# Setup loads in order of need, weight turns moved into the first stretch, and step tables of their own for the first and last stretch

**Trace summary.** One profiled execution on the slowest core, in us unless ns is written; L12 is line 12 of the kernel. 1 busy time (PEld: TensorE's weight loads), 2 busy tenths in 40 slices (PEclk: granted clock), 3 DMA queues, 4 the chain that ended last, 5 costly groups with the idle time before them and its releaser, 6 DMA issues.

```text
span 3399.5 us, 61759 instructions
## 1 busy us (share of the span) xinstructions
PE 3241.9 (95%) x19412; PEld 2164.5 (64%) x19412; DVE 2449.9 (72%) x11696; ACT 2043.0 (60%) x6688; POOL 188.3 (6%) x312
## 2 busy tenths in 40 slices
PE   5868999999999999999999999999999999999989
PEld 4655676665667666566766656676665667666555
DVE  1587777777877777787777778777777877777632
ACT  2665666657576665756666575666657566665523
POOL 1000000000000000000000000000000000000000
PEclk6988999999999999999999999999999999999999
DMA  6000101001010100101010010101001010100000
GB/s 211 16 25 27 35 23 35 12 18 37 15 35 23 35 12 18 37 15 35 23 35 12 18 37 15 35 23 35 12 18 37 15 35 23 35 11 12 26 5 7
DMA packets 102867, 96.34 MB, mean 28 GB/s; under 512 B 17378, under 2 KB 97102, under 8 KB 102030
## 3 DMA queue, kind: packets, MB, share of 16 engines
q1 hardware_dynamic: 102542, 92.40, 8.7%
HBM read 75.39 MB, written 16.97 MB: 27 GB/s over the span
## 4 chain that ended last, share of the span: by engine, by line
PE 84%; ACT 6%; DVE 5%; issue 3%; SPq 2%; POOL 0%; DVEq 0%; POOLq 0%; ACTq 0%
PE bank L1042 23%; PE bank L1057 11%; PE bank L971 10%; PE bank L893 7%; PE bank L985 7%; PE bank L853 6%; PE bank L870 4%; PE score L840 4%; PE bank L910 3%; PE bank L994 2%; ACT kM L1217 1%; PE bank L876 1%; ACT prob L1174 1%; PE bank L1004 1%; PE bank L1018 1%
## 5 line engine op out<-in xcount | busy, mean ns | idle before, releaser
L1174 ACT ACTIVATE prob<-score,neg_max 128x128 f32<-128x128 f32 x2048 | 657.2, 383 | 233.3 <-DVE neg_max L1370 125.9
L1183 ACT ACTIVATE probT<-bank 128x512 f32<-128x512 f32 x512 | 310.6, 607 | 452.1 <-PE bank L853 451.0
L971 PE MATMUL bank<-hB,w_m 128*128 128x512 f32 x1024 | 457.1, 592 | 0.0
L1387 DVE SCALAR_TENSOR_TENSOR prob<-left,prob 128x128 f32<-128x128 f32 x1024 | 244.7, 294 | 175.7 <-ACT prob L1174 171.6
L1042 PE MATMUL bank<-xnb,w_e 128*128 128x512 f32 x768 | 362.7, 594 | 0.0
L1042 PE MATMUL bank<-hB,w_e 128*128 128x512 f32 x768 | 361.2, 593 | 0.0
L1057 PE MATMUL bank<-w_e,hidden 128*128 128x256 f32 x1536 | 359.7, 379 | 0.4 <-ACT hB L1153 0.4
L853 PE MATMUL bank<-ident,prob 128*128 128x128 f32 x2048 | 316.9, 278 | 36.7 <-ACT probT L1183 15.5
L853 PEld LDWEIGHTS bank<-ident,prob 128*128 128x128 f32 x2048 | 240.8, 142 | 166.8 <-issue 121.9
L971 PEld LDWEIGHTS bank<-hB,w_m 128*128 128x128 f32 x1024 | 186.1, 190 | 194.6 <-issue 169.3
L1268 ACT ACTIVATE z<-bank,vectors 128x128 f32<-128x128 f32 x896 | 261.9, 403 | 78.6 <-PE bank L1042 57.5
(11 more groups left out here) (200 smaller groups left out, 5263.9 us busy)
## 6 DMA issues: line engine op xcount, KB each, us to landing
gate_a<-gates SPq DMA_DIRECT2D x128, 128.0 KB, 3.2
ctx_a<-in_ctx SPq DMA_DIRECT2D x64, 128.0 KB, 2.1
ctxT_kept<-ctxT SPq DMA_DIRECT2D x64, 128.0 KB, 2.2
gate_b<-gates SPq DMA_DIRECT2D x16, 512.0 KB, 4.5
ctx_b<-in_ctx SPq DMA_DIRECT2D x16, 512.0 KB, 5.8
ctxT_b<-ctxT_kept SPq DMA_DIRECT2D x16, 512.0 KB, 6.5
out<-z SPq DMA_DIRECT2D x64, 128.0 KB, 1.7
x_late<-in_x SPq DMA_DIRECT2D x40, 128.0 KB, 3.0
```

What stands on the lines that cost most here:

```text
L971: last = mm(ps[:, :], w_m1[:, kk, c0:c0 + P], hB[:, kk, :], start=kk == 0, stop=kk == KC - 1)
L1174: last = f_(prob[:, q, j, :], score[:, q, j, :], ACT.Exp, scale=float(D) ** -0.5, bias=neg_max[:, q, j:j + 1], **kw)
L1183: f_(probT[:, quarter_of(k), :, :].rearrange("p j n -> p (j n)"), ps[:, :], ACT.Copy).then_inc(d, 1)
L1387: last = v.scalar_tensor_tensor(prob[:, q, j, :], left[:, j, :], GONE, prob[:, q, j, :], ALU.is_equal, ALU.mult, accum_out=p_sum[:, u % 2, ...
```

**Starting point.**

| | before |
|---|---|
| time, median of 3 | 3402.76 us (3402.07 to 3407.01) |
| profiled execution: time / span | 3401.33 us / 3399.5 us |
| TensorE busy | 3241.9 us, 95% |
| VectorE busy | 2449.9 us, 72% |
| ScalarE busy | 2043.0 us, 60% |
| chain that ended last | TensorE 84%, ScalarE 6%, VectorE 5%, issue 3%, DMA issue 2% |
| first two of 40 slices (85 us each), TensorE busy in tenths | 5, 8 |
| granted TensorE clock there, in tenths | 6, 9 |

**Computes.**

```python
m = silu(mod) @ w_ada + b_ada                     # shift, scale, gate: 9 x 256 for each sequence
x = x + self_attn(ln(x) * (1 + sc1) + sh1) * g1
x = x + topk_cross_attn(ln(x) * (1 + sc2) + sh2, ctx) * g2
x = x + swiglu(ln(x) * (1 + sc3) + sh3) * g3
nx = layer_norm(x, gamma, beta)
evidence = softmax((nx @ Wq) @ (bank @ Wk).T / 16) @ (bank @ Wv)
combined = concat(nx, evidence, anchor)
routed = sum_e softmax(combined @ router_W + router_b)[e] * (silu(combined @ e_w1[e] + e_b1) @ e_w2[e] + e_b2)
g = sigmoid(silu(combined @ gate_w1 + gate_b1) @ gate_w2 + gate_b2)
out = x + g * (routed @ out_w + out_b)
```

**Patch.**

- SyncE issues the setup loads in another order: `cond`, `w_ada`, `b_ada` first, then what the bias rows and the first batch use; the weights that are only folded follow; `load_rest` issues the weights of stage B during the first stretch.
- `go` is gone. Engines enter when all four have signalled `s_ready`; TensorE also waits for the main weights of stage A.
- `turn_w`, `query` and `turn_e2` (transposes of weights and one product) move from `SETUP` to `FOLDS`, so that there are 29 folds in place of 19. `e2T` shrinks to two slots.
- The halving of `w_g2` and `b_m1` moves from VectorE's setup to ScalarE's fold `evidence_gate`.
- `FIRST` and `LAST` are tables of each engine's own for the first and last stretch.
- Some early tiles change places in memory, and the two later buffers for `x` are laid out apart.

```diff
-N_SMALL, N_FOLD, N_EVIDENCE, N_ANCHOR, N_MAIN_A, N_MAIN_B = 22, 5, 3, 5, 5, 7
+N_SMALL, N_FOLD, N_EVIDENCE, N_ANCHOR, N_MAIN_A, N_MAIN_B = 16, 5, 3, 6, 5, 9
...
-SETUP = (
-    [("cond", 0)] + [("turn_w", i) for i in range(3)] + [("turn_e2", i) for i in range(EC // 2)]
-    + [("query", 0), ("e_b2", 0)] + [("ada", i) for i in range(3)] + [("gates", i) for i in range(2)]
+SETUP = [("cond", 0)] + [("ada", i) for i in range(3)] + [("e_b2", 0)] + [("gates", i) for i in range(2)]
+
+FOLDS = (
+    [("turn_w", i) for i in range(3)] + [("query", 0)]
+    + [("evidence", i) for i in range(2 * E)] + [("evidence_gate", 0), ("evidence_router", 0)]
+    + [("anchor", i) for i in range(4)] + [("anchor_router", 0)]
+    + [(name, i) for i in range(EC // 2) for name in ("turn_e2", "e2_out")]
 )
-
-FOLDS = (
-    [("anchor", i) for i in range(4)] + [("anchor_router", 0)]
-    + [("evidence", i) for i in range(2 * E)] + [("evidence_gate", 0), ("evidence_router", 0)]
-    + [("e2_out", i) for i in range(EC // 2)]
-)
+ANCHORED = FOLDS.index(("anchor_router", 0))
...
+FIRST = {
+    "pe": """
+        fold.0 fold.1 turn_x.-1 q1k1.-1 scores.0 fold.2 fold.3 v.-1 turn.0 scores.1 turn.1 turn_x.0 values.0
+        q1k1.0 v.0 fold.4 turn.4 turn.5 scores.2 values.1 fold.5 project.1 turn.8 turn_ctx.1 scores.3 turn.9
+        fold.6 values.2 turn_x.1 fold.7 q2k2.1 q1k1.1 v.1 turn.12 scores.4 turn.13 fold.8 values.3 fold.9
+        turn.16 fold.10 project.2 turn.17 fold.11 fold.12 turn.18 turn_ctx.2 scores.5 fold.13 turn.19 turn_x.2
...
+    "dve": """
+        stats.-1 norm.-1 soft.0 soft.1 stats.0 v.-1 norm.0 soft.4 invert.0 output.0 soft.5 invert.1 v.0 soft.8
+        soft.9 output.1 residual.1 invert.2 stats.1 soft.12 norm.1 soft.13 output.2 v.1 invert.3 soft.16 soft.17
+        soft.18 output.3 pick.18 soft.19 residual.2 pick.19 stats.2 soft.20 soft.21 norm.2 invert.4 soft.22
+        output.4 pick.22 soft.23 v.2 pick.23 invert.5 soft.24 soft.25 soft.26 output.5 pick.26 soft.27
...
+LAST = {
+    "pe": """
+        mlp_a.0 mlp_b.0 mlp_a.1 mlp_b.1 mlp_a.2 mlp_b.2 mlp_a.3 mlp_b.3 mlp_a.4 mlp_b.4 mlp_a.5 mlp_b.5 mlp_a.6
+        mlp_b.6 mlp_a.7 mlp_b.7 mlp_down.0 mlp_down.1 mlp_down.2 mlp_down.3 mlp_down.4 mlp_down.5 mlp_down.6
...
-def segment(g, n, engine):
+def steps_of(text, g=0, n=None):
 
     out = []
-    for word in PLAN[engine].split():
+    for word in text.split():
         name, k = word.split(".")
-        if name in IS_B:
+        if name == "fold":
+            out.append(("fold", FOLDS[int(k)]))
+        elif name in IS_B:
             out.append(("B", (name, int(k))))
         else:
             step = (name, int(k) + SCALE.get(name, 1) * G * g)
-            out += [("A", step)] * valid(step, n)
+            out += [("A", step)] * (n is None or valid(step, n))
     return out
 
 
 def all_steps(n, engine):
 
-    out, f = [[]], 0
-    for step in first_segment(n):
-        out[0].append(("A", step))
-        if step[0] == "soft" and f < len(FOLDS):
-            out[0].append(("fold", FOLDS[f]))
-            f += 1
-    assert f == len(FOLDS)
-    out[0] += [("B", s) for s in NEXT]
-    for g in range(n // G - 1):
-        out.append(segment(g, n, engine))
-    return out + [[("B", s) for s in STAGE_B if s not in NEXT]]
+    return [steps_of(FIRST[engine])] + [steps_of(PLAN[engine], g, n) for g in range(n // G - 1)] \
+        + [steps_of(LAST[engine])]
...
         @block.sync
         def _(sp):
-            sp.dma_start(cond[:, :], t["cond_1024"]).then_inc(s_cond, 16)
+            def load(dst, src, done):
+                sp.dma_start(dst, src, allow_slow_non_contiguous=True).then_inc(done, 16)
+
+            def repeated(a, n):
+                return a.rearrange("(a n) -> a n", a=1).to_broadcast([n, C])
+
+            load(cond[:, :], t["cond_1024"], s_cond)
+            load(w_ada[:, :, :], rows(t["L0_xcond_w_ada"]), s_ada)
+            load(b_ada[:, :], cols(t["L0_xcond_b_ada"]), s_ada)
+            load(out_w[:, :, :], rows(t["L1_xcond_out_w"]), s_small)
+            for k in range(KC):
+                load(eb2T[:, k, :], t["L1_xcond_e_b2"].rearrange("e (k p) -> p k e", p=P)[:, k, :], s_small)
+            load(out_b3[:, :], repeated(t["L1_xcond_out_b"], 3 * 32), s_small)
+            sp.wait_ge(s_const, 6)
+            for row, name in ((R_GATE, "L1_xcond_gate_b2"), (R_SO, "L0_xcond_b_so"), (R_CO, "L0_xcond_b_co"),
+                              (R_M2, "L0_xcond_b_m2")):
+                load(bias_rows[row:row + 65:32, :], repeated(t[name], 3), s_small)
+            load(x_in[:, :, :], x_d[0], s_x)
+            load(w_qkv[:, :, :], rows(t["L0_xcond_w_qkv"]), s_main_a)
+            for i, at in enumerate(GATE_AT):
+                load(b_gate[:, i, :], repeated(t["L0_xcond_b_ada"][at:at + C], B), s_small)
+            for dst, name in ((b_qkv, "b_qkv"), (b_kv, "b_kv"), (b_q, "b_q")):
+                load(dst[:, :], cols(t[f"L0_xcond_{name}"]), s_small)
+            load(b_v[:, 0, :], repeated(t["L0_xcond_b_qkv"][2 * C:3 * C], P), s_small)
+            load(b_v[:, 1, :], repeated(t["L0_xcond_b_kv"][C:2 * C], P), s_small)
+            for dst, name in ((w_so, "w_so"), (w_q, "w_q"), (w_kv, "w_kv"), (w_co, "w_co")):
+                load(dst[:, :, :], rows(t[f"L0_xcond_{name}"]), s_main_a)
+            for b in range(2):
+                load(ctx_a[:, b, :], t["ctx_1024"][b], R[f"ctx_loaded{b}"])
             for dst, name in ((Wq, "Wq"), (Wk, "Wk"), (Wv, "Wv")):
-                sp.dma_start(dst[:, :, :], rows(t[f"L1_xcond_{name}"])).then_inc(s_qkv, 16)
-            for dst, name in ((out_w, "out_w"), (w_g2, "gate_w2")):
-                sp.dma_start(dst[:, :, :], rows(t[f"L1_xcond_{name}"])).then_inc(s_fold, 16)
+                load(dst[:, :, :], rows(t[f"L1_xcond_{name}"]), s_qkv)
+            for e, src in enumerate(e1_part(1)):
+                load(e1_ev[:, :, e * RH:(e + 1) * RH], src, s_evidence)
+            load(g1_raw[:, :, :], g_w1[:, KC:, :], s_raw)
+            load(r_raw[:, :, :], r_w[:, KC:, :], s_raw)
+            for e, src in enumerate(e1_part(2)):
+                load(e1_anchor[:, :, e * RH:(e + 1) * RH], src, s_anchor)
+
+            sp.wait_ge(s_ready, 4)
+            sp.dma_start(gates_d[:, :, :], gate_rows[:, :, :]).then_inc(R["gates_kept"], 16)
+            load(b_r[:, :], t["L1_xcond_router_b"].rearrange("(e a) -> e a", a=1), s_anchor)
             for e in range(E):
-                sp.dma_start(e2[:, 4 * e:4 * e + 4, :], rows(t["L1_xcond_e_w2"][e])).then_inc(s_fold, 16)
-            n_small = 0
...
-            assert n_small == N_SMALL
-            sp.dma_start(w_ada[:, :, :], rows(t["L0_xcond_w_ada"])).then_inc(s_ada, 16)
-            sp.dma_start(x_in[:, :, :], x_d[0]).then_inc(s_x, 16)
-            for dst, name in ((w_qkv, "w_qkv"), (w_so, "w_so"), (w_q, "w_q"), (w_kv, "w_kv"), (w_co, "w_co")):
-                sp.dma_start(dst[:, :, :], rows(t[f"L0_xcond_{name}"])).then_inc(s_main_a, 16)
-            for b in range(2):
-                sp.dma_start(ctx_a[:, b, :], t["ctx_1024"][b]).then_inc(R[f"ctx_loaded{b}"], 16)
-            sp.dma_start(g1_raw[:, :, :], g_w1[:, KC:, :]).then_inc(s_anchor, 16)
-            sp.dma_start(r_raw[:, :, :], r_w[:, KC:, :]).then_inc(s_anchor, 16)
-            for e, src in enumerate(e1_part(2)):
-                sp.dma_start(e1_anchor[:, :, e * RH:(e + 1) * RH], src).then_inc(s_anchor, 16)
-            for e, src in enumerate(e1_part(1)):
-                sp.dma_start(e1_ev[:, :, e * RH:(e + 1) * RH], src).then_inc(s_evidence, 16)
-            for dst, name in ((w_m1, "w_m1"), (w_m2, "w_m2")):
-                sp.dma_start(dst[:, :, :], rows(t[f"L0_xcond_{name}"])).then_inc(s_main_b, 16)
-            for e, src in enumerate(e1_part(0)):
-                sp.dma_start(w_e1[:, 0:KC, e * RH:(e + 1) * RH], src).then_inc(s_main_b, 16)
-            sp.dma_start(w_g1[:, 0:KC, :], g_w1[:, 0:KC, :]).then_inc(s_main_b, 16)
-            sp.dma_start(w_r[:, 0:KC, 0:E], r_w[:, 0:KC, :]).then_inc(s_main_b, 16)
-
-            sp.wait_ge(s_main_a, 16 * N_MAIN_A)
-            sp.wait_ge(s_ready, 4)
-            sp.sem_inc(go)
-
-            sp.dma_start(gates_d[:, :, :], gate_rows[:, :, :]).then_inc(R["gates_kept"], 16)
+                load(e2[:, 4 * e:4 * e + 4, :], rows(t["L1_xcond_e_w2"][e]), s_fold)
+            load(w_g2[:, :, :], rows(t["L1_xcond_gate_w2"]), s_fold)
+            load(b_m1[:, :], cols(t["L0_xcond_b_m1"]), s_fold)
             sp.wait_ge(R["gates_kept"], 16)
+
+            def load_rest():
+
+                load(b_e1[:, EC:EC + 2], cols(t["L1_xcond_gate_b1"]), s_anchor)
+                load(b_e1[:, 0:EC], t["L1_xcond_e_b1"].rearrange("e (m p) -> p (e m)", p=P), s_anchor)
+                for dst, name in ((w_m1, "w_m1"), (w_m2, "w_m2")):
+                    load(dst[:, :, :], rows(t[f"L0_xcond_{name}"]), s_main_b)
+                load(gamma[:, :], cols(t["L1_xcond_ln_gamma"]), s_main_b)
+                load(beta[:, :], cols(t["L1_xcond_ln_beta"]), s_main_b)
```

(125 more changed lines are left out.)

**Predicted.** The first 290 us were taken as not bound like the kernel's middle, with neither VectorE nor TensorE full. From 3402.8 us, 26 for setup and 20 net for the first stretch came off: 3357 us, 8 in 10 between 3336 and 3377.

**Outcome.** Run time went down by 1.6%.

The changed kernel takes 3349.97 us (median of 4, 3348.2 to 3350.3); the kernel before, in the runs set beside it, 3403.76 us (median of 4, 3402.07 to 3407.01). The ratio is 0.984, 95% interval 0.9823 to 0.9857, so 53.8 us are gone. The forecast was 3357 us (3336 to 3377).

What follows compares the result with a forecast made beforehand.

Steps and rivals of the forecast that it cites:

- Setup: Before the first stretch: w_ada issued second, there by 11 us; entry at about 31 us, 26 earlier, fully on the path.
- First stretch: After entry: about half of 31 us of VectorE's waits for ScalarE, plus 6.8, less 2; net 20 us.
- half of two such waits: From 200 to 225 us VectorE loses 16.1 and 15.0 us waiting for ScalarE; about half of the 31 us credited.
- The moved weight turns and the query product: First stretch: some 9 us of added TensorE work, mostly hidden by TensorE's idle third; 2 us charged.
- The early layer norm: First stretch: FIRST puts lnb.3 earlier, saving the 6.8 us that TensorE stands for the first group's layer norm.
- The last stretch: End of the kernel: LAST leaves each engine's order of work as it was, so nothing counted.

**Why the prediction was right.**

The kernel is 53.8 us faster (3403.8 to 3350.0 us, ratio 0.984), and 46 had been forecast. All of it lies before the first MLP product, which starts at 237.1 us instead of 291.2; from there to the end it is 3109.3 us against 3108.3. The cause is double. Engines enter the first stretch (the part before the first MLP product) 24.7 us earlier, since the loads that setup waits for are issued first, weight turns have left setup, and the release no longer stands behind SyncE's loads of stage B. And the stretch itself is 29.4 us shorter, by the step tables of each engine's own.

- Setup, forecast 26 us, measured 24.7. The forecast was that the conditioning weights, issued second instead of behind 31 other loads, would lie there by 11 us, that the chain from their first product to the gate rows would take 16 us and 3 to 5 more, and that the 7 us between the last setup step and the release would vanish. The first product came at 11.13 us, the chain took 21.2 us, and 0.1 us is left of the 7.1. The addition came to 5.0 us, the upper end of what was allowed: the chain waited 2.25 us for the load of a bias and took the bias products (1.88 us) in.
- The first product waited last not for the 2304 KB of w_ada, which landed at 10.1 us, but for the 9 KB of its bias b_ada, issued 0.6 us later and landed at 11.1 us. The load issued behind b_ada took 7.32 us to issue. Of the 9.1 us that b_ada took to land, most was standing behind w_ada: its 2304 single elements moved from 8.8 to 10.5 us, as 2336 packets under 512 bytes (the line below), and only 16 such packets had moved from 1.4 to 8.8 us. The Trainium skill, "DMA: Bandwidth & Descriptors", section "Rules for kernel authors", says that a strided last dimension becomes one descriptor for each element; the trace agrees, with about one packet for each element.

```profile
DMA packets 2348, 0.10 MB, mean 56 GB/s; under 512 B 2336, under 2 KB 2339, under 8 KB 2339
```

- First stretch, forecast 20 us net, measured 29.4. The mechanism was as forecast: TensorE and VectorE both had room, and VectorE lost it waiting for ScalarE. The forecast credited half of two such waits. Over the whole first stretch VectorE's wait for ScalarE's reciprocals fell from 21.6 to 6.1 us and that for the exponentials of the cross scores from 16.1 to 5.4, so about 70% of the two went; VectorE's idle time fell by 28.7 us at the same busy time (153.9 and 153.2 us). So this credit was too small.
- The forecast had no term for TensorE's clock, and there was one. TensorE's idle time in the stretch fell by 26.6 us (64.5 to 37.9); the products that both kernels have there took 157.0 us in place of 169.6, at a mean granted clock of 0.88 against 0.84; and the moved products added 9.8 us. These three make up the 29.4 us. So the 9.4 us that the forecast fell short are not the waits alone: part of them is this missing term.
- That the order of steps did this, and not the earlier loads or the earlier entry, is shown by the two halves: with the tables alone on the old setup the stretch is 204.2 us in place of 234.1 and the kernel 3372.5 us (ratio 0.9905, 0.989 to 0.9919); with the new setup alone on the old common list the stretch is 253.2 us and the kernel 3390.4 us (0.9961, 0.9947 to 0.9975).
- The moved weight turns and the query product, some 9 us of TensorE work by the forecast and 9.8 by the trace, were charged 2 us. Under the tables they cost about 0.5 (204.7 us against 204.2 with ten folds fewer and the old setup), but in the common list 12 (by the medians) to 19 (by the profiled execution). There TensorE's busy time grew by 15.6 us, 8.6 of them the moved products and the rest a lower clock, its idle time by 3.5, and VectorE's wait for ScalarE rose from 21.6 to 39.4 us. So the halves do not add up: 12.0 and 30.0 us alone, 53.8 together. The forecast took the cost of the moved work as a fixed sum; it depends on the order that it is put in.
- The early layer norm was credited with the 6.8 us that TensorE had waited for it, and the trace agrees. With the norm alone put back to the end of the tables the first MLP product came 6.9 us further from entry and the wait was 8.4 us; the time, 3354.2 us, is too near for its interval to part it from the change.
- The largest single piece found is the place of the early output steps (ScalarE's copy of the reciprocals and VectorE's product with them). With five of ScalarE's copies and two of VectorE's products put back behind one or two more softmax steps the kernel took 3361.4 us and the stretch 216.8 us, 12.1 longer: 6.0 us more of VectorE's wait, and 14.3 us in which TensorE waited for a PSUM bank that this step frees (the same wait was 0.8 us in the change). What makes up the other ten of the 29.4 us was not taken apart, and single pieces need not add up.
- The last stretch was forecast to give nothing, as its tables hold the order of the common list; 3108.3 and 3109.3 us behind the first MLP product agree.

Leaving the turns in setup, behind the conditioning products, was not tried, so how much of the 24.7 us is due to moving them and how much to the order of the loads stays open.

**What to carry to other kernels.**

A list of steps that all engines walk in one order makes every engine wait for its neighbour's backlog; where no engine is full, look for the waits of the busiest engine for a small copy that stands behind large work on another, and for the step that frees a buffer, and move those ahead. Work that is taken out of a serial setup is not free where it lands: put into the common list it cost 12 to 19 us, and about half a microsecond in an order of its own for each engine, where it filled time in which TensorE would have stood. Read the setup as a chain: what the last step waits for, by one load after the other, tells which load goes first.

**What the runs showed of the hardware beyond that.**

The granted clock that the profile shows did not tell the speed of the conditioning products. The 48 of them took 10.48 us before, at a granted clock of 0.50 from 34 to 44 us, and 10.50 us after, where the profile shows 1.00 from 11.2 to 21.6 us: 0.22 us each both times. Later products of the same form (128x128 weights, 64 columns) took 0.22 us each at 0.50 (32 in 7.09 us, new setup on the common list) and 0.12 us at 1.00 (16 in 1.98 us at 91 us of the changed kernel). So in the first 22 us of the changed kernel TensorE went at the pace of the lower level, whatever the profile shows there; why it shows 1.00, no run tells. In this stretch the products' own durations are the surer measure.

Elsewhere the two agree. Sixteen products of queries and keys took 3.75 us at 37.63 us after, at a granted clock of 0.50 (1.2 GHz), and the next sixteen 1.95 us at 53.96, at 1.00 (2.4 GHz); TensorE had stood for 1 to 3 us at a time before the first and worked with few gaps before the second. In the kernel before, the same first sixteen took 3.76 us at 62.49 us, again at 0.50. A wait may cost more than its own length: with the new setup on the common list, 2.46 us of standing were followed by 20 us at 0.50, in which TensorE was busy for 19.0. That the standing itself lowered the clock was not tested alone.
